# Vision tower with attention and mixture of experts: expert weights in pieces at the end of attention, a value projection earlier, and 2 KB rows in the final stage

### What does this kernel compute?

```python
h = patches @ W.T + b + pos                                   # 768 -> 256
h = layernorm(h + windowed_attention(h) @ Wo)                 # 16 heads of 16
x = h + causal_attention(rmsnorm(h, ln1), rope) @ wo          # 16 heads, 8 kv heads
n = rmsnorm(x, ln2)
topv, topi = top_k(softmax(n @ router_w), 2)                  # 2 of 8 experts
moe = sum over the two of weight * ((silu(n @ w_gate[e]) * (n @ w_up[e])) @ w_down[e])   # 256 -> 896 -> 256
h = layernorm(h + x + moe)
```

### What does the change do?

The first two experts' weights are loaded in four column pieces each, at the end of steps 20, 21, 22 (two), 23 (two) and 24 (two), in place of step 3. On TensorE the second layer's value projection goes ahead of the first layer's product with the values. In the final stage a partition holds two adjacent rows instead of rows 128 apart, so each piece of a transfer is 2 KB instead of 1 KB (the residual's load, the rows' loads and the store), and the ring has 5 slots; each batch has a semaphore of its own.

```diff
-YRING = 3
+YRING = 5
+PIECES = 4
+PIECE = EXPERT_COLS // PIECES
+WEIGHT_PIECES = {}
+for i, at in enumerate((0, 1, 2, 2, 3, 3, 4, 4)):
+    WEIGHT_PIECES.setdefault(LOOP_END + at, []).append((i // PIECES, i % PIECES))
...
-        y_in = [sem(f"y_in{i}") for i in range(YRING)]
+        y_in = [sem(f"y_in{i}") for i in range(3)]
...
-                if step == 3:
+                if step == LOOP_END:
                     pool.wait_ge(AB[0]["v"], 3)
                     pool.wait_ge(AB[1]["v"], 1)
                     pool.wait_ge(AB[0]["y"], 2)
                     pool.wait_ge(pat_low, len(to_split))
-                    for e in range(RAW):
-                        pool.dma_start(raw[e][:], expert_w[:, e]).then_inc(expert_loaded[e], 16)
+                for e, piece in WEIGHT_PIECES.get(step, ()):
+                    col = slice(piece * PIECE, (piece + 1) * PIECE)
+                    pool.dma_start(raw[e][:, col], expert_w[:, e, col]).then_inc(expert_loaded[e], 16)
...
+                if live(step, 2):
+                    project_v(1, Lb[2], s - 1, early)
                 if live(step, 1):
                     if past(s):
                         pe.wait_ge(AB[0]["z"], s)
                     values(0, Y, s)
-                if live(step, 2):
-                    project_v(1, Lb[2], s - 1, early)
...
+        rows_in = y_in + y_placed + y_fetched[0:2]
...
-                    sp.dma_start(out[b * 2 * TILE:(b + 1) * 2 * TILE, :].rearrange("(g r) d -> r g d", r=TILE),
+                    sp.dma_start(out[b * 2 * TILE:(b + 1) * 2 * TILE, :].rearrange("(r g) d -> r g d", r=TILE),
...
-                    pool.wait_ge(expert_loaded[e % RAW], 16 * (e // RAW + 1))
+                    pool.wait_ge(expert_loaded[e % RAW], 16 * (e // RAW + PIECES))
...
-                pool.dma_start(sums, residual[0:TOKENS, :].rearrange("(g r) d -> r g d", r=TILE)).then_inc(base_loaded, 16)
+                pool.dma_start(sums.rearrange("p (b g) d -> p b g d", g=2),
+                               residual[0:TOKENS, :].rearrange("(b r g) d -> r b g d", r=TILE, g=2)).then_inc(base_loaded, 16)
...
-                        pool.dma_start(yrow[:, b % YRING, k], yk[r0:r0 + 2 * TILE, :].rearrange("(g r) d -> r g d", r=TILE))\
-                            .then_inc(y_in[b % YRING], 16)
+                        pool.dma_start(yrow[:, b % YRING, k], yk[r0:r0 + 2 * TILE, :].rearrange("(r g) d -> r g d", r=TILE))\
+                            .then_inc(rows_in[b], 16)
...
-                act.wait_ge(expert_loaded[0], 16)
+                act.wait_ge(expert_loaded[0], 16 * PIECES)
...
-                    pe.wait_ge(y_in[b % YRING], 32 * (b // YRING + 1))
+                    pe.wait_ge(rows_in[b], rows_in_first[b] + 32)
```

More of the change, by code:

```diff
@@ L57 @@
 LOOP_END = GROUPS - 2
+PIECES = 4
[3 more added lines that the diff above has]
+    WEIGHT_PIECES.setdefault(LOOP_END + at, []).append((i // PIECES, i % PIECES))
+assert PIECE * PIECES == EXPERT_COLS
 def program(nc, patches, tok_w, tok_b, pos, a_wqk, a_wv, a_wo, b_wqk, b_wv, b_wo, ln1, ln2, router,
@@ L970, in program @@
         assert BATCHES * 2 == OUT_TILES
+        rows_in = y_in + y_placed + y_fetched[0:2]
+        rows_in_first = [0] * 3 + [16 * ((TILES - 1 - i) // 4 + 1) for i in range(4)] + [16 * ((TILES - 1 - i) // 4 + (i < (TILES - 1) % 4)) for i in range(2)]
         yrow = raw[1][:, 0:YRING * 4 * DIM].rearrange("p (i k g d) -> p i k g d", i=YRING, k=2, d=DIM)
```

### What did one profiled run look like?

How to read it: one execution, slowest core, us unless ns; L and a number is a source line. 1 busy time by engine, 2 the same in 40 slices (tenths; PEclk the granted TensorE clock), 3 DMA queues, 4 the chain that set the end, 5 groups by cost and what they waited for, 6 DMA issues and landing times.

```text
span 919.5 us, 20633 instructions
## 1 busy us (share of the span) xinstructions
PE 833.7 (91%) x6131; PEld 752.0 (82%) x6132; DVE 526.0 (57%) x1435; ACT 352.6 (38%) x942; POOL 535.9 (58%) x504
## 2 busy tenths in 40 slices
PE   5778799999999999999873699999999999999975
PEld 4567699999999999999763599999999999999931
DVE  1455476677776777767854454555555455545426
ACT  1434355656556565665544121112111211121115
POOL 2444366656666657666553997462845568782252
PEclk9999799999999999999975799999999999999999
DMA  6213422222222222212112444414141145442136
GB/s 207 55 37 136 184 66 74 71 68 65 66 78 64 72 65 66 79 45 69 54 49 85 155 156 148 148 34 154 28 149 34 33 147 154 145 148 66 56 113 214
DMA packets 61941, 88.22 MB, mean 96 GB/s; under 512 B 19381, under 2 KB 51690, under 8 KB 60884
## 3 DMA queue, kind: packets, MB, share of 16 engines
q1 hardware_dynamic: 49056, 41.26, 15.9%
q0 software_dynamic: 10352, 45.02, 14.2%
q10 hardware_dynamic: 2500, 1.52, 0.6%
HBM read 51.27 MB, written 22.80 MB: 81 GB/s over the span
## 4 chain that ended last, share of the span: by engine, by line
PE 72%; issue 8%; POOL 7%; SPq 5%; DMA 4%; DVE 2%; ACT 1%; ACTq 0%; POOLq 0%; DVEq 0%
PE L L781 6%; SPq L294 5%; PE X L1279 5%; PE X L1280 4%; PE X L1281 4%; PE L L1281 4%; PE L L1280 4%; PE L L1279 4%; PE L L1303 4%; PE Y L806 3%; PE Y L1280 3%; PE Y L1279 3%; PE Y L1281 3%; PE X L806 3%; PE L L758 3%
## 5 line engine op out<-in xcount | busy, mean ns | idle before, releaser
L1209 DVE CAST act_high<-L 128x512 fp32r<-128x512 f32 x86 | 53.7, 624 | 168.2 <-PE L L1303 168.2
L1056 POOL TENSOR_TENSOR w_high<-raw,nil 128x5376 fp32r<-128x5376 f32 x7 | 64.0, 9147 | 77.8 <-PE L L1281 77.8
L357 POOL TENSOR_TENSOR ot_low<-work,ot_high 128x216 fp32r<-128x216 f32 x44 | 24.9, 566 | 128.5 <-ACT ot_high L486 128.5
L1279 PE MATMUL L<-w_high,act_high 128*128 x301 | 92.0, 306 | 0.0
L346 POOL TENSOR_TENSOR work<-work 108x768 f32<-108x768 f32 x44 | 69.2, 1573 | 36.3 <-DMA work<-work 36.2
L1281 PE MATMUL L<-w_high,act_low 128*128 x301 | 85.3, 283 | 0.0
L1280 PE MATMUL L<-w_low,act_high 128*128 x301 | 85.1, 283 | 0.0
L781 PE MATMUL L<-work 128*128 128x108 f32 x616 | 80.2, 283 | 4.3 <-ACT xt_high L456 3.0
L1058 POOL TENSOR_TENSOR w_low<-raw,w_high 128x5376 fp32r<-128x5376 f32 x7 | 82.7, 11819 | 0.5
L781 PEld LDWEIGHTS L<-work 128*128 128x128 f32 x616 | 74.5, 197 | 8.3 <-ACT xt_high L456 6.0
L1130 ACT ACTIVATE sg<-Y 128x384 f32<-128x384 f32 x43 | 21.1, 491 | 148.4 <-PE Y L1281 148.4
(11 more groups left out here) (229 smaller groups left out, 2385.2 us busy)
## 6 DMA issues: line engine op xcount, KB each, us to landing
raw<-in_expert_w POOLq DMA_DIRECT2D x8, 2688.0 KB, 9.2
work<-work SPq DMA_DIRECT2D x396, 36.0 KB
work<-in_patches SPq DMA_DIRECT2D x22, 324.0 KB, 3.1
xa<-expert_rows_in SPq DMA_DIRECT2D x43, 128.0 KB, 2.1
yt<-expert_rows_out POOLq DMA_DIRECT2D x42, 128.0 KB, 2.4
raw<-token_rows_out POOLq DMA_DIRECT2D x18, 256.0 KB, 4.4
expert_rows_out<-rr SPq DMA_DIRECT2D x22, 128.0 KB
expert_rows_out<-hc SPq DMA_DIRECT2D x21, 128.0 KB, 1.7
```

The costliest lines, as they stand in the source:

```text
L1056: P.tensor_tensor(h, raw[e % RAW][:], nil[:].to_broadcast([128, EXPERT_COLS]), ALU.add).then_inc(high_part, 1)
L1209: V.tensor_copy(high, src).then_inc(high_done, 1)
L1279: T.matmul(ps, x[0], w_high, start=start, stop=False)
```

### What were the times without the change?

| what | value |
|---|---|
| median of the runs | 921.56 us |
| profiled execution, its own time | 921.3 us |
| span of its trace | 919.5 us |
| mean granted TensorE clock | 0.962 |
| TensorE matmul busy | 833.7 us (91%) |
| TensorE matmul busy from 150 to 175 us, clock there | 24.48 us, 1.00 |
| VectorE, ScalarE, GpSimd busy | 526.0, 352.6, 535.9 us |

### What was predicted before the run?

Different things bound it where the change acts: early, GpSimd's wait for spread transfers; in the changed final stage, TensorE's matmuls. 9 - 2.5 + 1 + 4.5 = 12 us off 921.56 gave 909.5 us, range 904 to 916.

### Did it help?

Faster: a run takes 1.0% less time than it did.

The changed kernel takes 912.08 us (four runs, 910.35 to 913.35), against 921.54 us for the kernel before beside it: a ratio of 0.9896, with a 95% interval from 0.9868 to 0.9923. That is 9.5 us faster, inside the forecast range of 904 to 916 and 2.6 us above the forecast of 909.5.

What follows compares the result with a forecast made beforehand.

Steps and rivals of the forecast that it cites:

- The stall removed: Early attention: moving the weights' load removes GpSimd's 9.87 us wait for the small spread transfers, for 9 us gained.
- 1 us for the clock: Around the early stall: the clock was 0.89 there and 1.00 later, credited as 1 us gained.
- The pieces' price: Late attention steps: 0.5 us for each of eight pieces, less idle TensorE's absorption, plus GpSimd's issuing: about 2.5 us back.
- The value projection ahead: TensorE in attention: second layer's value projection moved ahead needs no new wait, as its low part is ready; neutral.
- The final stage: Final stage: nineteen 1 us TensorE matmuls need 19 to 20 us; 4 us gained, plus 0.5 from shorter end transfers.
- the first and last transfers would be shorter: Final stage: a shorter first and last transfer gains 0.5 us more.
- The strongest rival: Last attention steps: pieces delay them 2 us each, 16 in all; final stage stays transfer-bound; about 927.5 us; slower 0.02.

### Why was the prediction right, and which steps missed?

**Main cause.** The kernel became 9.5 us faster (921.54 to 912.08 us) through two gains. With only the weights' load moved from step 3 to pieces in steps 20 to 24 it took 917.99 us against 922.67, 4.7 us less (ratio 0.9959, 0.9932 to 0.9985); with only the new final stage it took 916.99 us against 922.67, 5.7 us less (0.9940, 0.9917 to 0.9963). The two ratios multiply to 0.9899, which is the 0.9896 of the whole change within the intervals. The new order on TensorE nets nothing that can be measured: with it put back the kernel took 0.9872 of before, with it 0.9896, and the intervals overlap (0.9834 to 0.9910 and 0.9868 to 0.9923).

**The stall removed: forecast 9 us, and 1 us for the clock. Right, and slightly more.** Two whole expert weights (5,376 KB) were loaded while the small transfers that spread the values were under way. DMA stood at 408 GB/s from 90 to 97 us, GpSimd waited 9.87 us, and TensorE had no matmul at all in that stretch. Its clock was 0.50 from 95 to 100 us and 0.53 from 100 to 105 us, and it did 26 matmul records in 5 us where it does about 50 at full clock. With the load gone the two residual sums around it are 20.3 us apart in place of 31.6: 11.3 us. TensorE's wait is 8.98 us of that; the slow clock accounts for the rest, as an inference from the matmul counts. The Trainium skill, DMA: Bandwidth & Descriptors, section "Where 436 GB/s comes from", gives about 435 GB/s as the ceiling of the fabric into the core's memory; the trace agrees, with 408 GB/s at a busy share of 1.03. The same section of the Trainium skill puts the limit of a load from DRAM lower, at about 358 GB/s; the 408 GB/s measured here lie above that, with 5.51 of the 6.12 MB moved from 84 to 104 us on the queue of these loads, and the measurement decides. At a busy share of 1.03 a small transfer found no idle DMA engine in the stall.

**The pieces' price: forecast 2.5 us. This term missed.** The step that failed was the charge of 0.5 us for each of the eight pieces, less what an idle TensorE would absorb. With only the weights' move, on the old order, the lead of 10.0 us over the kernel before fell to 4.6 us over the last steps, so the pieces cost 5.4 us. With the whole change but a ring of 3 in the final stage it fell by 5.4 us, with the whole change but the old order by 5.9 us, and in the changed kernel's trace by 8.7 us. The mechanism was the one forecast: a piece lies in the way of the spread transfers, GpSimd waits for them in program order, and the low part that TensorE needs comes late. GpSimd's waits for spread values in the late steps were 4.2 us before, 8.3 to 12.7 us in four kernels with pieces in steps 20 to 24, and 3.8 to 5.5 us in three kernels without pieces among the spreads. Two things were not in the forecast. A single such wait grew by 2.0 to 3.0 us (1.00 to 3.43, 2.27 to 4.28, 0.66 to 3.69), not by 1.2. And a long wait of TensorE can cost clock too: around a wait of 3.67 us the granted clock from 445 to 450 us was 0.66, and twelve matmuls took 2.73 us in place of 1.65. That it is the collision, and neither GpSimd's issues nor weight traffic in the last steps as such, is shown by putting all eight pieces into step 24, behind the last spread: the lead then fell by only 2.0 us, no more than with both weights loaded whole at step 3 again (2.3 us). The kernel took 908.70 us, or 0.9833 of before (0.9797 to 0.9868), with the same issues and the same bytes; its interval just touches that of the changed kernel. The Trainium skill, DMA: Bandwidth & Descriptors, section "Queues, rings and completion order", says that each DMA engine takes turns between the queues it has work for, a packet at a time; by that, small transfers on another queue are slowed by a bulk load and not shut out until its end. The trace of before agrees: the small transfers of the stall, which are on SyncE's queue, had landed by 96.28, while the two weights, on GpSimd's, took 14.8 us from their issue at 84.53 and DMA still moved 401 GB/s from 98 to 100 us. No run here measured the turns themselves.

**The value projection ahead: forecast neutral. Right for the total, wrong in its parts.** The forecast saw that the projection's input would be there in time in a steady step, and said nothing would change. In fact each steady step became 0.15 us shorter, about 2.5 us in sixteen; with the order put back, steps were as long as before. The value projection starts 0.46 us sooner behind the query and key projection than the product with the values did, and a wait of 0.40 us later in the step gives back 0.31 of it. But in four profiled kernels with the new order the second layer's first residual sum was 2.5 to 3.4 us late, against 0 to 1.2 us in four with the old one, and the late steps lost 2.0 and 2.3 us even with no piece among the spreads, against 0.6 us with the old order. The early lateness is clear of what the kernels of one order differ by; the late one is a difference of single traces, and with pieces the two orders overlap (5.4 and 8.7 us against 5.4 and 5.9). A steady step was read, and the steps at both ends, where the same instruction stands ahead of other work, were not.

**The final stage: forecast 4.5 us, measured 5.7 us alone. Right in direction, its bound mis-sized.** The forecast took TensorE for the limit, with 19 matmuls of 1 us. Eight matmul records take 3.60 us, so a matmul of two records is 0.9 us and two for a batch 1.8 us; in the new stage the chain is VectorE's statistics and small steps, one batch every 1.94 us. From the first matmul on loaded rows to the last batch's statistics it took 18.0 us (887.31 to 905.30), where it had been 23.7 us (888.97 to 912.67) and the forecast had 19 to 20: the waiting between batches has gone. It was also forecast that the first and last transfers would be shorter, by 0.5 us together. They were: the first matmul on loaded rows starts 3.6 to 4.1 us after the first issue in six kernels with 2 KB pieces, against 4.2 and 4.35 us in the two with 1 KB, and the median store went from 3.9 to 2.0 us from issue to landing. The ring and the larger pieces share it: with a ring of 3 and 2 KB pieces the stage took 32.8 us in its trace, with both 28.4 to 29.8, with neither 34.9 and 38.0.

**The strongest rival** had the late pieces cost 16 us, 2 us each, and the final stage stay bound by its transfers. The pieces cost 5.4 to 8.7 us, between the charge and the rival, and the final stage gained. The forecast of 909.5 us was 2.6 us low because the pieces' term was 3 to 6 us too small, while the stall and the final stage each gave 1 to 1.3 us more than their terms. That the errors had opposite signs is luck: 11.3 and 5.7 us less 5.4 to 8.7 us is a gain of 8.3 to 11.6 us, and 9.5 us was measured.

### What carries over to other kernels?

A bulk load is cheap or dear by which small transfers are in flight beside it: the same eight pieces cost 5.4 to 8.7 us among the spread transfers and 2.0 us or less behind the last of them. Look for the stretch in which no engine waits for a small transfer, and put the load there. Price such a collision with the idle time it makes on TensorE and with the slow clock that can follow, and read the steps at both ends of a pipeline as well as a steady one. In a stage of short batches, count the dependent small operations of one batch on each engine; once transfers run ahead, the longest such sum sets the pace.

### What was not expected of the hardware?

One moved group of matmuls made a steady step of 19.3 us 0.15 us shorter, with TensorE's matmuls busy 196.8 of the 200 us from 200 to 400 with the old order and 196.0 with the new one. So there is a gain inside stretches that look full: 0.46 us at one hand-over between groups, of which 0.31 went back into a wait. Two profiled executions with the same attention code differed by 4.3 us at the end of attention, and GpSimd's waits for spread values by 4.4 us (12.7 and 8.3). In the stall before the change, with no matmul after 90 us, the clock was 1.00 from 92 to 94 us and 0.50 from 96 to 98. From 475 to 500 us, where TensorE's matmuls are busy 13.53 of 25 us before and 10.53 after the change, the clock was at 0.50 in four of five stretches of 5 us in both kernels and at 0.84 in the fifth, so the matmuls there run mostly at half speed.
